# Waits per feature half for four products, and per token tile for the transposes, in a fused attention and expert layer

### Which function is being tuned?

```python
x = x + attn(layernorm(x))
x = x + ffn(layernorm(x))

# attn: shift by one token, mix, three products, a scan over time, a product
xk = x * mix_k + xx * (1 - mix_k)          # the same for xv, xr; xx is x one token before
k, v, r = xk @ Wk, xv @ Wv, xr @ Wr
rwkv = sigmoid(r) * wkv(w, u, k, v)        # running maximum and two running sums over time
out = rwkv @ Wo

# ffn: causal depthwise convolution, pointwise product, 2 of 8 experts, feed-forward
x1 = x + silu(pointwise(conv(x)))
rw = softmax of the two largest router logits of x1
combined = sum over e of rw[e] * silu(x1 @ expert_w[e] + expert_b[e])
h  = rmsnorm(x1 + combined @ out_w)
out = h + ff_up(gelu(ff_down(h)))
```

### What does the change do?

Two helpers of the TensorE stream change, with their callers. `transpose_all` goes tile by tile instead of half by half, waits for each tile, and announces both feature halves in the last tile's turn. `product` waits, in its first output half, for each half of its input separately. The waits for all tiles or all halves ahead of the calls go away.

```diff
-            def transpose_all(src, done):
+            def transpose_all(src, done, tile_ready, seq):
+                for t in range(NT):
+                    te.wait_ge(tile_ready.sem, tile_ready.at(seq, t + 1))
+                    for h in range(H):
+                        mm = nc.tensor.transpose(pt[:, h, t * P:(t + 1) * P], src[:, t, h * P:(h + 1) * P], ident[:])
+                        if t == NT - 1:
+                            mm.then_inc(done.sem, 1)
+
+            def product(dst, weight, m, src, done, part, seq, counts):
                 for h in range(H):
-                    for t in range(NT):
-                        mm = nc.tensor.transpose(pt[:, h, t * P:(t + 1) * P], src[:, t, h * P:(h + 1) * P], ident[:])
-                    mm.then_inc(done.sem, 1)
-
-            def product(dst, weight, m, src, done):
-                for h in range(H):
+                    if m == 0:
+                        te.wait_ge(part.sem, part.at(seq, counts[h]))
                     mm = nc.tensor.matmul(dst, weight[:, h, m * P:(m + 1) * P], src[:, h, :],
                                           start=h == 0, stop=h == H - 1)
                 mm.then_inc(done.sem, 1)
...
-                    te.wait_ge(xn1_ready.sem, xn1_ready.at(n))
...
-                    transpose_all(xn1, t1_done)
+                    transpose_all(xn1, t1_done, xn1_ready, n)
...
-                    te.wait_ge(xn2_ready.sem, xn2_ready.at(b))
...
-                    transpose_all(xn2, t2_done)
+                    transpose_all(xn2, t2_done, xn2_ready, b)
...
-                    te.wait_ge(conv.sem, conv.at(f))
...
-                    product(pk[:, half, :], wpw, half, cv, pw_done)
+                    product(pk[:, half, :], wpw, half, cv, pw_done, conv, f, (H + 1, 2 * H))
...
-                    te.wait_ge(mixed.sem, mixed.at(a, 2))
...
-                        product(pk[:, half, :], wa[:, 0], half, xk, kvr_done)
+                        product(pk[:, half, :], wa[:, 0], half, xk, kvr_done, mixed, a, (1, 2))
...
-                    te.wait_ge(mixed.sem, mixed.at(a, 4))
...
-                        product(pk[:, half, :], wa[:, 1], half, xv, kvr_done)
+                        product(pk[:, half, :], wa[:, 1], half, xv, kvr_done, mixed, a, (3, 4))
...
-                    te.wait_ge(mixed.sem, mixed.at(a))
...
-                        product(pk[:, half, :], wa[:, 2], half, xr, kvr_done)
+                        product(pk[:, half, :], wa[:, 2], half, xr, kvr_done, mixed, a, (5, 6))
...
-                    te.wait_ge(h_ready.sem, h_ready.at(g))
...
-                    transpose_all(hh, t4_done)
+                    transpose_all(hh, t4_done, h_ready, g)
```

### What did one profiled run look like?

The page is one execution under the profiler, slowest core; times in us unless marked ns, Lnnn a source line. Parts: engine busy times, 40 slices in busy tenths (PEclk is TensorE's granted clock), DMA queues, the critical chain, the costliest instruction groups (busy, mean ns, idle before and its releaser), DMA issues.

```text
span 941.5 us, 16007 instructions
## 1 busy us (share of the span) xinstructions
PE 891.2 (95%) x4374; PEld 495.5 (53%) x4374; DVE 848.4 (90%) x1557; ACT 739.6 (79%) x1285; POOL 201.7 (21%) x436
## 2 busy tenths in 40 slices
PE   5677999999999999999999999999999999979896
PEld 3453555555555555555555555555555555445444
DVE  6998999999999999999999999999999999966563
ACT  5768788888878897888888888888889888665553
POOL 2010413122131312322131222213121221211100
PEclk9979999999999999999999999999999999979998
DMA  6110101002020100101010010201010010100000
GB/s 218 46 45 0 47 0 46 24 1 68 0 67 0 45 22 1 65 0 68 0 49 17 29 38 0 67 0 67 0 45 22 3 44 1 46 0 23 1 23 23
DMA packets 28790, 29.68 MB, mean 32 GB/s; under 512 B 2106, under 2 KB 28500, under 8 KB 28500
## 3 DMA queue, kind: packets, MB, share of 16 engines
q1 hardware_dynamic: 28756, 29.27, 9.4%
HBM read 20.87 MB, written 8.39 MB: 31 GB/s over the span
## 4 chain that ended last, share of the span: by engine, by line
PE 54%; DVE 28%; issue 13%; ACT 3%; DVEq 1%; POOL 1%; DMA 0%; SPq 0%; POOLq 0%; ACTq 0%
PE pk L470 13%; DVE comb L1458 9%; PE pe L489 7%; PE pe L487 7%; PE pe L488 7%; PE po L561 6%; PE pe L485 3%; PE pt L689 3%; PE pt L464 3%; DVE pp L1257 2%; PE po L530 2%; DVE xr L1199 2%; DVE num L1155 2%; DVE yo L1210 2%; DVE xv L1199 1%
## 5 line engine op out<-in xcount | busy, mean ns | idle before, releaser
L1458 DVE SCALAR_TENSOR_TENSOR comb<-ye,rw,comb 128x256 f32<-128x256 f32 x448 | 214.7, 482 | 19.3 <-ACT comb L814 4.5
L805 ACT ACTIVATE ye<-pe 128x512 f32<-128x512 f32 x256 | 152.3, 595 | 99.7 <-PE pe L489 97.5
L489 PE MATMUL pe<-weh,x1l 128*128 128x512 f16 x512 | 194.0, 379 | 0.0
L488 PE MATMUL pe<-wel,x1h 128*128 128x512 f16 x512 | 194.0, 379 | 0.0
L487 PE MATMUL pe<-weh,x1h 128*128 128x512 f16 x512 | 194.0, 379 | 0.0
L485 PE MATMUL pe<-brow,ones 128*128 128x512 f16 x256 | 97.0, 379 | 0.0
L436 POOL TENSOR_TENSOR msv<-ms,rms_eps_c 128x2 f32<-128x2 f32 x32 | 17.3, 542 | 356.1 <-ACT sq L834 356.1
L488 PEld LDWEIGHTS pe<-wel,x1h 128*128 128x128 f16 x512 | 50.1, 98 | 60.4
L489 PEld LDWEIGHTS pe<-weh,x1l 128*128 128x128 f16 x512 | 50.1, 98 | 60.4
L487 PEld LDWEIGHTS pe<-weh,x1h 128*128 128x128 f16 x512 | 50.1, 98 | 49.5
L398 POOL TENSOR_TENSOR mo<-st 128x4 f32<-128x4 f32 x28 | 6.6, 235 | 307.9 <-DVE st L1219 164.3
(11 more groups left out here) (176 smaller groups left out, 1960.8 us busy)
## 6 DMA issues: line engine op xcount, KB each, us to landing
xa<-in_x SPq DMA_DIRECT2D x16, 512.0 KB, 3.5
xres<-in_x SPq DMA_DIRECT2D x16, 512.0 KB, 4.4
out_y<-yo SPq DMA_DIRECT2D x15, 512.0 KB, 3.0
ye<-in_w_expert SPq DMA_DIRECT2D x2, 1024.0 KB, 7.5
wa<-in_w_attn SPq DMA_DIRECT2D x1, 1024.0 KB, 11.0
out_y<-yo SPq DMA_DIRECT2D x2, 256.0 KB, 2.1
wpw<-in_w_pw SPq DMA_DIRECT2D x1, 256.0 KB, 11.1
wout<-in_w_out SPq DMA_DIRECT2D x1, 256.0 KB, 7.1
```

The source lines that it names most:

```text
L488: nc.tensor.matmul(dst, x1h[:, h, tok], wel[:, h, cols], start=False, stop=False)
L489: mm = nc.tensor.matmul(dst, x1l[:, h, tok], weh[:, h, cols], start=False, stop=h == H - 1)
L805: act.activation(ye[:, i % NY, :], pe[:, i % 2, :], ACT.Silu, scale=1.0 / WSCALE).then_inc(ye_ready.sem, 1)
L1458: v.scalar_tensor_tensor(out=comb[:, t, :], in0=src, scalar=rw[:, t, e:e + 1], in1=comb[:, t, :], op0=ALU.mult, op1=ALU.add).then_inc(comb ...
```

### What were the times without the change?

| | before |
|---|---|
| time, median of 3 runs | 942.85 us (938.65 to 944.01) |
| profiled execution: its time | 943.41 us |
| profiled execution: its span | 941.5 us |
| PE busy | 891.2 us (95%) |
| DVE busy | 848.4 us (90%) |
| ACT busy | 739.6 us (79%) |
| chain that ended last | PE 54%, DVE 28%, issue 13%, ACT 3% |
| granted TensorE clock, mean | 0.982 of full |

### Faster or slower?

About level: a run takes 0.41% less time than it did.

| | before | after |
|---|---|---|
| time, median of 20 runs each | 943.59 us (938.65 to 945.38) | 939.22 us (938.05 to 940.67) |
| ratio | | 0.9959, 95% interval 0.9949 to 0.9968 |
| profiled execution: time, span | 943.41, 941.5 us | 940.15, 938.3 us |
| chain that ended last | PE 54%, DVE 28%, issue 13% | PE 87%, DVE 2%, issue 2% |

What follows compares the result with a forecast made beforehand. TensorE and VectorE, both almost always busy, were taken to bound the loop, with VectorE setting most of the ramp. From 942.85 us, 1 us for the loop and 2 us for the ends gave 939.9 us, range 934.5 to 944.5.

Steps and rivals of the forecast that it cites:

- within 0.5%: Whole kernel: the forecast case that the time changes by no more than 0.5% either way, chance 0.54.
- In the loop a shortened wait pays only if what it feeds moves too: Loop passes of 54.3 us: TensorE and VectorE both almost always busy, so shorter waits alone need not shorten a pass.
- The two waits before r and the pointwise product together give 0.4 us: TensorE's waits of 0.48 and 0.56 us for second halves: starting on first halves gains 0.4 us together, not 1.0.
- The late announcement of the first transposed half gives 0.33 us back in each pass: Transposes of hh: first half announced after the seventh instead of the fourth, 0.33 us later, delaying ScalarE's copy and its chain.
- The net gain is 0.1 us a pass, 1 us over the loop: Loop: 0.4 us gained less 0.33 us given back, some 0.1 us a pass, about 1 us over 12 passes.
- The ramp and the drain gain 2 us by starts per tile or half: Kernel ends: earlier starts save 0.3 to 0.7 us at each of six or so TensorE waits; 2 us, VectorE limiting the ramp.

### Why was the prediction right in its sum and wrong in steps?

The forecast was 939.9 us, 0.3% less; the measured median is 939.22 us, ratio 0.9959 (0.9949 to 0.9968), and "within 0.5%" was its likeliest case. The main cause is the half waits of the four products: with them alone, and the transposes as before, the kernel took 0.9953 of the time before (0.9937 to 0.9970). The transposes per tile alone made it slower, 1.0049 (1.0033 to 1.0064). In the steps below, a pass is one turn of the pipeline over its sequences, the ramp is its filling, and the draining passes are those at the end in which no sequence is left for k, v and r. That the sum came out so near is partly luck: the loop gave more than forecast, and the two ends gave what was forecast for a reason that the forecast did not have.

- *In the loop a shortened wait pays only if what it feeds moves too.* Right. TensorE starts the r and the pointwise product 0.65 us earlier in the pass, and the pass is only 0.17 us shorter (54.27 to 54.10 us); TensorE idles 0.82 us ahead of the router instead of 0.36 us.
- *The two waits before r and the pointwise product together give 0.4 us.* Mis-sized and incomplete: TensorE's starts moved by 0.65 us. The trace put a third wait, 0.67 us ahead of the k product, down to "issue", and the forecast passed over it. It belongs to the gain: with the half wait TensorE's load for k starts right behind the last expert product, and VectorE's wait of 0.20 us for rms (the scale of `hh`), which is made later in the same pass, vanishes; the scan behind it then starts 15.13 instead of 15.23 us after the pass's running maximum.
- *The late announcement of the first transposed half gives 0.33 us back in each pass.* The size was right, the place of the limit was not. With the transposes changed alone a pass took 54.61 us, 0.34 us more than before. With the half waits it costs 0.03 us (54.10 against 54.07 us), as much as profiles of one loop differ, because TensorE then has a lead to pay it from. What caps the gain at 0.2 us is probably VectorE, though no run tests it: its waits in the loop are down to 0.25 us for x1h and 0.22 us for its own rw a pass, and TensorE's longer idle time ahead of the router ends with VectorE's x1l.
- *The net gain is 0.1 us a pass, 1 us over the loop.* Mis-sized: 0.17 us a pass, 1.7 us over thirteen passes. One half wait is not enough for it. With the k product's alone a pass took 54.29 us (rms no longer waited for, the silu of the pointwise product waited for instead); with the pointwise product's alone 54.30 us (rms still waited for); with all four 54.07 us. Whether k needs r, the pointwise product or both beside it was not tried.
- *The ramp and the drain gain 2 us by starts per tile or half.* The sum was near, the mechanism failed. In the profiles the ramp lost 2.7 us and the drain won 4.2 us, and both are mostly the granted clock of TensorE. Starting per tile bought almost nothing in the ramp: the waits of TensorE for normalised tiles fell from 11.4 to 4.5 us, yet VectorE's third running maximum started only at 79.32 us instead of 79.41 us. Later in the ramp TensorE was done with r earlier, sat idle for 5.75 us instead of 3.36 us, and the pointwise product then ran at a clock of 0.50 and took 6.58 us instead of 3.67 us. With identity matmuls, which nobody reads, in that idle time the ramp ended at 95.19 us instead of 97.94 us. How much of this loss is the change's own is not shown: of the 2.57 us by which r ended earlier, 1.67 us are a v product that ran at full clock (3.70 us) and in the profile before did not (5.37 us), and in another profile of the unchanged ramp v ran at full clock too, the pointwise product took 5.22 us, and the ramp ended at 96.61 us. In the first draining pass the clock of the kernel before fell to 0.50 and that of the changed one did not; with identity matmuls as filler in that pass, and no half wait, the drain of the kernel before took 138.67 us instead of 142.96 us, close to the 138.77 us with the change, though 1.4 us of this fall in the next pass, which had no filler. The direct gain of the earlier starts is below 1 us: the two draining passes, where the clock stayed up, took 49.52 and 42.19 us with the change (in two profiles) and 49.85 and 42.66 us with the filler alone.
- *How much of the clock's part is in the median* stays less certain than in the profiles. The kernel before comes with its clock up in some runs and down in others (939.4 to 941.6 us at 0.986 to 0.988, 943.9 to 946.3 us at 0.975 to 0.981, in one series of 19), and identity matmuls in the first draining pass did not move its median (0.9990, 0.9970 to 1.0010). Of the 4.4 us between the medians, some 1.7 us are the loop by the profiles; the remaining 2.7 us or so should then be the two ends. With the half wait in the pointwise product alone, which leaves the loop as it was, the ratio is 0.9978 (0.9956 to 1.0000), which fits the ends.

The Trainium skill ("TensorE: Matmul & The Clock Gate", Part 1: The HAM clock gate) says that the throttled state is the default and activity releases it. The traces agree: 0.50 behind 5.75 us of idle time, 1.00 at the same place once that time is filled.

### What carries over to other kernels?

Split a wait by what its consumer needs first, but expect of it only what the next engine on the path can take; here two half waits that bring nothing one at a time (54.29 and 54.30 us a pass) shorten the pass to 54.07 us together with the rest. A reordering that announces a result later was free here only where its engine had a lead: test it alone too, where it cost 0.34 us a pass. An idle time put down to "issue" at the head of a product may still be a wait for data, so compare it with the end of the operand's last writer before leaving it out.

### What was not expected of the hardware?

An engine that finishes early can lose by it. TensorE's r product of the ramp ended 2.6 us earlier (81.45 against 84.02 us), and behind the longer idle time (5.75 us instead of 3.36 us) the following product ran at 1.2 GHz, 2.9 us slower. Work that nobody reads, put in that place, gave it back. The same happened in one profile of the unchanged ramp (5.04 us idle, product 5.22 us), so such a loss is not the change's alone. The clock also differs between runs of one program: the kernel before spans 7 us in one series, in two groups that differ by their mean granted clock (0.986 to 0.988 and 0.975 to 0.981).
